# First-layer queries made inside the context loop, one chunk of 512 rows a turn

### What is the reference?

```python
x = x + tanh(g_xattn[0]) * L0_xattn(layernorm(x), ctx, ctx, fside, mask1, ...)
x = x + tanh(g_ffn[0])   * L0_ffn(layernorm(x), ...)
x = x + tanh(g_xattn[1]) * L1_xattn(layernorm(x), ctx, ctx, mask0, ...)
x = x + tanh(g_ffn[1])   * L1_ffn(layernorm(x), ...)
# in each attention, 16 heads of 8:
q = layernorm(x) @ wq + bq          # (16*256, 128)
k, v = ctx @ wk + bk, ctx @ wv + bv # (16*1601, 128)
logits = q k^T / sqrt(8); attn = softmax(masked logits) (* fside in layer 0)
out = attn @ v @ wo + bo
```

### What does the change do?

`queries_phase` becomes what `context_phase` was, with a chunk of the queries in each turn of two batches; `context_phase` now only keeps the names of its outputs. All of `x` is loaded behind the first context tiles, in eight transfers. In each turn VectorE measures the chunk's rows ahead of part (0,0) and normalises them ahead of part (0,1); TensorE turns them behind the values of (0,1) and projects them behind those of (1,0); VectorE scales ahead of (1,1), takes the first remainder behind that part's key remainders and the last one behind its values; ScalarE's root, copy and two roundings stand among its key steps. SyncE stores the chunk at the end of the turn. The two new PSUM tiles (a bank each) come from the value buffers, which shrink from two banks each to one: a batch's 13 value tiles now leave in seven groups of two, four in the first part and three in the second, where they left in four groups of up to four.

```diff
--- before.py
+++ after.py
@@ -175,6 +175,16 @@
 def context_phase(nc, kept, w, k_stack, v_rows):
+    kept["stacks"] = k_stack, v_rows
+def queries_phase(nc, kept, w, layer, x_rows, q_stack):
+    assert layer == 0 and NC == B // 2
+    ident = kept["ident"]
+    k_stack, v_rows = kept["stacks"]
@@ -187,7 +197,18 @@
         rest = [c.sb(f"rest{l}", [P, S2]) for l in range(2)]
         v_stage = c.sb("v_stage", [P, 2, 2, NG, KT, 32])
         k_ps = c.ps("k_ps", [P, 4, BANK])
-        v_ps = c.ps("v_ps", [P, 2, 4, 2 * P])
+        v_ps = c.ps("v_ps", [P, 2, 2, 2 * P])
+        wq, bq = c.sb("wq", [P, P]), c.sb("bq", [P, 1])
+        x_in, normed = c.sb("x_in", [P, NC, TPC, P]), c.sb("normed", [P, TPC, P])
+        stats, moments = c.sb("stats", [P, TPC, 6]), c.sb("moments", [P, TPC, 2])
+        deviation, inverse = c.sb("deviation", [P, TPC]), c.sb("inverse", [P, TPC])
+        x_t, scaled, q_rest = c.sb("x_t", [P, CH]), c.sb("scaled", [P, CH]), c.sb("q_rest", [P, CH])
+        q_part = c.sb("q_part", [P, 3, CH], BF16)
+        t_ps, q_ps = c.ps("t_ps", [P, BANK]), c.ps("q_ps", [P, BANK])
+        x_loaded, stats_made, moments_made, var_made, root_made, inverse_made, normed_made = (
+            c.sem(n) for n in ("x_loaded", "stats_made", "moments_made", "var_made", "root_made", "inverse_made", "normed_made"))
+        turned, x_t_made, q_made, scaled_made, q_high_made, q_rest_made, q_mid_made, q_low_made, q_stored = (
+            c.sem(n) for n in ("turned", "x_t_made", "q_made", "scaled_made", "q_high_made", "q_rest_made", "q_mid_made", "q_low_made", "q_stored"))
         weights_in, zeroed = c.sem("weights_in"), c.sem("zeroed")
         ctx_in = [c.sem(f"ctx_in{s}") for s in range(2)]
         k_made, v_made = c.sem("k_made"), c.sem("v_made")
@@ -195,7 +216,9 @@
         v_out = c.sem("v_out")
         k_stored = [c.sem(f"k_stored{s}") for s in range(2)]
         v_stored = [c.sem(f"v_stored{s}") for s in range(2)]
-        VC = -(-KT // 4)
+        VK = 2
+        VC = -(-KT // VK)
+        V_OF = (range(0, VC // 2 + 1), range(VC // 2 + 1, VC))
         kview = k_ps[:].rearrange("p a b -> p (a b)")[:, 0:S2]
         HALVES = ((0, 2 * BANK), (2 * BANK, S2))
@@ -209,6 +232,16 @@
                     sp.dma_start(bv[:, l * P:(l + 1) * P], w[f"bv{l}"].partition_broadcast(P)).then_inc(weights_in, 16)
                 for s in range(2):
                     sp.dma_start(ctx_t[:, s, :], w["ctx_t"][s]).then_inc(ctx_in[s], 16)
+                sp.dma_start(wq[:], w["wq0"]).then_inc(weights_in, 16)
+                sp.dma_start(bq[:], w["bq0"]).then_inc(weights_in, 16)
+                for n in range(NC):
+                    sp.dma_start(x_in[:, n], x_rows[n * TPC:(n + 1) * TPC].rearrange("j p d -> p j d")).then_inc(x_loaded, 16)
+                def store_queries(i):
+                    sp.wait_ge(q_low_made, i + 1)
+                    at = slice(i * CH, (i + 1) * CH) if isinstance(i, int) else bass.ds(i * CH, CH)
+                    for t, (qp, _) in enumerate(TERMS):
+                        sp.dma_start(q_stack[0, :, t * DH:(t + 1) * DH, at], q_part[:, qp]).then_inc(q_stored, 16)
                 def store_keys(b, s, l, first):
@@ -236,11 +269,13 @@
                         with sp.Else():
                             store_keys(b, s, 1, 0)
                             store_values(b, s, 1, 0)
+                    store_queries(i)
                 looped(sp, 0, B // 2, two_batches)
                 for s in range(2):
                     sp.wait_ge(k_stored[s], B // 2 * 2 * 3 * 16)
                     sp.wait_ge(v_stored[s], B // 2 * 2 * 16)
+                sp.wait_ge(q_stored, NC * NTERM * 16)
             @block.gpsimd
             def _(pool):
@@ -259,7 +294,17 @@
             @block.tensor
             def _(pe):
-                pe.wait_ge(weights_in, 8 * 16)
+                pe.wait_ge(weights_in, 10 * 16)
+                def turn_x(i):
+                    pe.wait_ge(normed_made, i + 1)
+                    for j in range(TPC):
+                        last = nc.tensor.transpose(t_ps[:, j * P:(j + 1) * P], normed[:, j], ident[:])
+                    last.then_inc(turned, 1)
+                def project(i):
+                    pe.wait_ge(x_t_made, i + 1)
+                    nc.tensor.matmul(q_ps[:], wq[:], x_t[:], start=True, stop=True).then_inc(q_made, 1)
                 def two_batches(i, _):
                     for s in range(2):
@@ -272,19 +317,40 @@
                                 for n0, n1 in KCUTS[2 * h:2 * h + 2]:
                                     last = nc.tensor.matmul(kview[:, n0:n1], wk[:, l, :], ctx_t[:, s, n0:n1], start=True, stop=True)
                                 last.then_inc(k_made, 1)
-                            for v in range(2 * l, 2 * l + 2):
+                            for v in V_OF[l]:
                                 pe.wait_ge(v_out, held(b * VC + v - 1))
-                                for kt in range(4 * v, min(4 * v + 4, KT)):
-                                    last = nc.tensor.matmul(v_ps[0:width(kt), v % 2, kt % 4, :],
+                                for kt in range(VK * v, min(VK * (v + 1), KT)):
+                                    last = nc.tensor.matmul(v_ps[0:width(kt), (s * VC + v) % 2, kt % VK, :],
                                                             ctx_t[:, s, kt * P:kt * P + width(kt)], wv[:], start=True, stop=True)
                                 last.then_inc(v_made, 1)
+                            if (s, l) == (0, 1):
+                                turn_x(i)
+                            if (s, l) == (1, 0):
+                                project(i)
                 looped(pe, 0, B // 2, two_batches)
             @block.scalar
             def _(act):
-                act.wait_ge(weights_in, 8 * 16)
+                act.wait_ge(weights_in, 10 * 16)
+                def root(i):
+                    act.wait_ge(var_made, i + 1)
+                    nc.scalar.activation(deviation[:], deviation[:], ACT.Sqrt).then_inc(root_made, 1)
+                def copy_x(i):
+                    act.wait_ge(turned, i + 1)
+                    nc.scalar.copy(x_t[:], t_ps[:]).then_inc(x_t_made, 1)
+                def highest(i):
+                    act.wait_ge(scaled_made, i + 1)
+                    act.wait_ge(q_stored, i * (NTERM * 16))
+                    nc.scalar.copy(q_part[:, 0], scaled[:]).then_inc(q_high_made, 1)
+                def middle(i):
+                    act.wait_ge(q_rest_made, i + 1)
+                    nc.scalar.copy(q_part[:, 1], q_rest[:]).then_inc(q_mid_made, 1)
                 def two_batches(i, ends):
                     for s in range(2):
@@ -295,8 +361,16 @@
                             for h, (n0, n1) in enumerate(HALVES):
                                 act.wait_ge(k_made, (b * 2 + l) * 2 + h + 1)
                                 nc.scalar.activation(part[s][l][0][:, n0:n1], kview[:, n0:n1], ACT.Identity, bias=bk[:, l:l + 1]).then_inc(high_made, 1)
+                            if (s, l) == (1, 0):
+                                copy_x(i)
+                            if (s, l) == (1, 1):
+                                highest(i)
                             act.wait_ge(rest_made, (b * 2 + l) * 2 + 2)
                             nc.scalar.copy(part[s][l][1][:], rest[l][:]).then_inc(mid_made, 1)
+                            if (s, l) == (0, 0):
+                                root(i)
+                            if (s, l) == (1, 1):
+                                middle(i)
                         if not ends:
                             act.wait_ge(v_made, b * VC + VC)
@@ -306,157 +380,77 @@
             @block.vector
             def _(dve):
-                dve.wait_ge(weights_in, 8 * 16)
+                dve.wait_ge(weights_in, 10 * 16)
                 dve.wait_ge(zeroed, 1)
+                def measure(i):
+                    dve.wait_ge(x_loaded, NC * 16)
+                    for j in range(TPC):
+                        last = nc.vector.bn_stats(stats[:, j], x_in[:, one(i), j].rearrange("p a d -> p (a d)"))
+                    last.then_inc(stats_made, 1)
+                    dve.wait_ge(stats_made, i + 1)
+                    dve.nop(nofuse=True)
+                    for j in range(TPC):
+                        last = nc.vector.bn_aggr(moments[:, j], stats[:, j])
+                    last.then_inc(moments_made, 1)
+                    dve.wait_ge(moments_made, i + 1)
+                    nc.vector.tensor_scalar(deviation[:], moments[:, :, 1], EPS, None, ALU.add).then_inc(var_made, 1)
+                def normalise(i):
+                    dve.wait_ge(root_made, i + 1)
+                    nc.vector.reciprocal(inverse[:], deviation[:]).then_inc(inverse_made, 1)
+                    dve.wait_ge(inverse_made, i + 1)
+                    for j in range(TPC):
```

(65 more changed lines are left out.)

### What did one profiled run look like?

How to read it: one execution, slowest core, us unless ns; L and a number is a source line. 1 busy time by engine, 2 the same in 40 slices (tenths; PEclk the granted TensorE clock), 3 DMA queues, 4 the chain that set the end, 5 groups by cost and what they waited for, 6 DMA issues and landing times. The chain is left out here.

```text
span 2958.9 us, 78585 instructions
## 1 busy us (share of the span) xinstructions
PE 2513.8 (85%) x30119; PEld 1677.8 (57%) x30119; DVE 2247.4 (76%) x4695; ACT 2025.5 (68%) x2825; POOL 1585.5 (54%) x984
## 2 busy tenths in 40 slices
PE   6982499999999999999999999648852999999365
PEld 4651277777777777777777777538730233333165
DVE  4764589989889889889888998566664887774465
ACT  3552589999898988989988999417741466666121
POOL 3550577777777777777777777237721010010064
PEclk9995699999999999999999999859975799999678
DMA  5994633233423343334323331211144433320413
GB/s 185 311 291 115 121 85 90 72 79 80 96 69 77 77 96 78 73 83 87 79 69 85 86 83 34 84 49 51 52 121 107 68 68 68 63 52 20 122 40 90
DMA packets 286242, 270.36 MB, mean 91 GB/s; under 512 B 74552, under 2 KB 263576, under 8 KB 285848
## 3 DMA queue, kind: packets, MB, share of 16 engines
q1 hardware_dynamic: 273648, 238.06, 33.0%
q0 software_dynamic: 7168, 14.69, 1.7%
q10 hardware_dynamic: 5056, 12.61, 1.3%
HBM read 189.15 MB, written 75.52 MB: 89 GB/s over the span
## 5 line engine op out<-in xcount | busy, mean ns | idle before, releaser
L1099 POOL TENSOR_TENSOR attention_prob<-attention_prob,attention_side 128x1024 f32<-128x1024 f32 x512 | 1118.9, 2187 | 364.9 <-ACT attention_prob L1192 364.6
L1230 DVE CUSTOM_DVE_ANT_0 attention_prob<-attention_s_ps,attention_away 128x1602 f32<-128x1602 f32 x512 | 935.2, 1827 | 170.5 <-PE attention_s_ps L1142 121.0
L1192 ACT ACTIVATE attention_prob<-attention_prob,attention_lowest 128x1602 f32<-128x1602 f32 x512 | 837.0, 1635 | 129.1 <-DVE attention_lowest L1230 124.8
L1152 PE MATMUL attention_t_ps<-ident,attention_prob 128*128 128x128 f32 (+1 forms) x6656 | 864.4, 278 | 21.5 <-POOL attention_prob L1099 9.1
L1152 PEld LDWEIGHTS attention_t_ps<-ident,attention_prob 128*128 128x128 f32 (+1 forms) x6656 | 716.4, 141 | 218.4 <-issue 179.3
L1203 ACT COPY attention_turned_sb<-attention_t_ps 128x512 f32<-128x512 f32 x1024 | 542.6, 580 | 66.4 <-PE attention_t_ps L1152 66.2
L1166 PE MATMUL attention_o_ps<-attention_turned_sb,attention_values 128*8 128x128 f32 x13312 | 459.1, 273 | 0.0
L1245 DVE TENSOR_TENSOR attention_turned_sb<-attention_t_ps,attention_side_t 128x512 f32<-128x512 f32 (+1 forms) x640 | 426.9, 684 | 20.9 <-PE attention_t_ps L1152 20.9
L1166 PEld LDWEIGHTS attention_o_ps<-attention_turned_sb,attention_values 128*8 128x8 f32 x13312 | 311.7, 89 | 77.0 <-ACT attention_turned_sb L1203 53.5
L837 DVE CUSTOM_DVE_ANT_0 attention1late_waste<-attention1late_a_ps,attention1late_away 128x449 bf16<-128x449 f32 x512 | 298.1, 624 | 57.0 <-PE attention1late_a_ps L709 53.7
L800 ACT ACTIVATE attention1late_prob<-attention1late_b_ps 128x1024 f32<-128x1024 f32 (+1 forms) x256 | 262.1, 1024 | 115.7 <-PE attention1late_b_ps L740 109.0
(11 more groups left out here) (236 smaller groups left out, 2604.3 us busy)
## 6 DMA issues: line engine op xcount, KB each, us to landing
attention_mask<-in_mask SPq DMA_DIRECT2D x32, 800.5 KB, 6.0
k_stack<-context_part SPq DMA_DIRECT2D x48, 400.2 KB, 6.2
attention_side<-in_side SPq DMA_DIRECT2D x32, 512.0 KB, 3.9
v_rows<-context_v_stage SPq DMA_DIRECT2D x16, 832.0 KB, 5.7
attention_values<-v_rows SPq DMA_DIRECT2D x64, 208.0 KB, 2.5
attention_queries<-q_stack SPq DMA_DIRECT2D x64, 192.0 KB, 4.6
context_ctx_t<-in_ctx_t ACTq DMA_DIRECT2D x14, 800.5 KB, 7.7
attention_keys<-k_stack SPq DMA_DIRECT2D x64, 150.2 KB
```

The costliest lines, as they stand in the source:

```text
L1099: nc.gpsimd.tensor_tensor(prob[:, n % NSLOT, 0:GT * P], prob[:, n % NSLOT, 0:GT * P], side[:, qt], ALU.mult).then_inc(weighted, 1)
L1152: last = nc.tensor.transpose(t_ps[0:m, bank, j * P:(j + 1) * P], prob[:, (step * HG + j) % NSLOT, kt * P:kt * P + m], ident[:])
L1192: nc.scalar.activation(prob[:, n % NSLOT], prob[:, n % NSLOT], ACT.Exp, bias=lowest[:, u:u + 1], scale=-1.0, accum_out=total[:, u:u + 1]). ...
L1230: nc.vector.tensor_tensor_reduce(prob[:, n % NSLOT].rearrange("p (a k) -> p a k", a=2), s_ps[:, :, 0:HALF], away[:, qt].rearrange("p (a k) ...
```

### What were the times without the change?

| what | value |
| --- | --- |
| three runs, us | 2958.94, 2962.87, 2963.72 |
| median, us | 2962.87 |
| the profiled execution: its own time, us | 2961.28 |
| the profiled execution: span of the profile, us | 2958.9 |
| busy: TensorE, VectorE, ScalarE, GpSimd, us | 2513.8, 2247.4, 2025.5, 1585.5 |
| mean granted clock of TensorE | 0.919 |

### What did the forecast say?

The prediction took TensorE to bound the context phase. Its terms, -73 + 42 + 14 + 6 + 6 + 5 = 0, gave 2964 us, no change, with a range of 2940 to 2992.

### What happened to the run time?

Slower: a run takes 0.6% more time than it did.

The changed kernel takes 2977.47 us (median of four runs, 2974.49 to 2982.3), the kernel before 2960.9 us beside it: a ratio of 1.006, with a 95% interval from 1.0045 to 1.0075, so slower by 0.6%, inside the stated range and above its likeliest case. The profiled execution took 2982.3 us, its span is 2980.3 us.

What follows compares the result with a forecast made beforehand.

Steps and rivals of the forecast that it cites:

- Leaving out the queries phase: Between context and attention phases: the queries phase's load, chain and barrier go, saving 73.2 us, all on the path.
- the shrunken value buffers: Context loop: TensorE fills both smaller buffers in 1.7 us, then waits for VectorE; 2.65 us a batch, 42 us in all.
- VectorE's other query steps fit into its waits for keys: Context loop: VectorE's query steps other than the first remainder fill time it spends waiting for keys, adding nothing.
- The forecast's way to slower: Context loop: TensorE at half clock, turns about 48 us instead of 30, about 3105 us; any slowing over 0.2% had chance 0.37.
- TensorE's added matmuls: Context loop: a turn's four transposes and its projection add about 1.75 us to TensorE, 14 us in all.
- The first remainder's delay: Context loop: VectorE's first query remainder delays the value evictions by 0.7 us a turn, 6 us in all.
- The start: Start of the context loop: the first remainder waits for all of x, about 6 us.
- The end: End of the context loop: the last turn's query stores stand alone, about 5 us.

### Why the prediction came out 13 us low

The change moved the making of the first layer's queries from a phase of its own into the context loop, and shrank TensorE's value buffers in PSUM to make room. It was forecast at 2964 us, no change, with a range of 2940 to 2992; it measured 2977.47 us against 2960.9, 0.6% slower. That lies inside the range, but by a path that the prediction did not name: a cost of 22 us that it had put at nothing, of which other terms that it had set too high took back about a third.

**The main cause of the outcome.** Leaving out the queries phase saves 73.2 us; what came into the loop costs 91.0 us. The largest part of that is the shrunken value buffers, 42 us, which was forecast. The part that turns a draw into a loss was not: VectorE's last remainder of each chunk (the subtraction that makes the third bf16 part of the queries) is held by GpSimd's subtraction on the keys and takes 3.00 us instead of 0.68. With that one operation reading PSUM instead of SBUF, the kernel took 2956.45 us, 0.9995 of the kernel before (0.9977 to 1.0013), and the attention phase began 22.3 us earlier; with the operation moved to GpSimd, the kernel took 2958.63 us, 0.9998 of it (0.9982 to 1.0013).

**The step that failed: "VectorE's other query steps fit into its waits for keys".** The prediction put these steps at nothing. At the durations of the queries phase they do fit: in the run with one of its operands in PSUM, where the last remainder takes 0.68 us, VectorE was done with it and with the next chunk's measurement 0.17 us before ScalarE let it go on. But those durations were taken where GpSimd was idle. In the loop GpSimd subtracts for 3.23 us behind every part, just when the last remainder's turn comes. The operation ends 0.54 us after GpSimd's does; the next part's key remainder, behind it in VectorE's order, starts 1.85 us late, and TensorE's wait for a value buffer in that part is 2.96 us instead of 1.10. The Trainium skill's page "SBUF — State Buffer", section "SBUF: two separate sides", states that a VectorE operation with two SBUF inputs and a GpSimd operation that reads SBUF exclude each other, the later one blocking fully. The traces agree for this pair: 3.00 us with two SBUF operands, 0.68 us with one of them in PSUM, beside the same subtraction.

**The forecast's way to slower was the right kind, and much too large.** It named the clock: TensorE, no longer always busy, at half its clock in the whole loop, about 3105 us. The clock did fall, behind that wait of about 3 us in five of the seven turns after the first, but each fall cost 1.7 us: a turn of two batches then took 33.45 us instead of 31.7. Filling the wait with unused matmuls kept the clock up in those places: the kernel took 2969.57 us, 8 us less, and the attention phase began 9.7 us earlier. So of the 22 us that hang on the held operation about 13 are the wait itself (seven turns of 1.86 us) and about 8.5 the clock (five falls of 1.7 us).

**What held.** The shrunken value buffers were put at 42 us from two durations, the time to fill two groups of two tiles against the moment VectorE begins to empty them; alone in the kernel before, the shrunken buffers moved the next phase by 42.3 us and the whole time by 39.8 us (1.0127, 1.0100 to 1.0154). The whole then rose less than the phase, because in that run the queries phase took 68.7 us instead of 73.2; why, was not tried. TensorE's added matmuls were put at 14 us and are about 10: the projection takes 0.86 us a turn and the four transposes 0.44 us, 1.3 us together where 1.75 was forecast. The first remainder's delay is 0.6 us a turn, as forecast (0.7): the wait in that part is 1.70 us against 1.10. The start was put at 6 us and is about 6.5 (the second part's keys come 7.9 us later, of which 1.4 is the buffers' own wait). The end was put at 5 us and is 2.4: 15.0 us from the last value matmul to the attention phase, against 12.7 us from it to the queries phase before.

**The sum, to the start of the attention phase:** -73.2 + 42.3 + 10 + 5 + 6.5 + 2.4 + 22.3 = 15.3, against 17.8 measured. Most of the missing 2.5 us probably lies in the 42.3: in the run with the shrunken buffers alone the first key matmuls took 4.44 us against 5.78, and 11.6 us passed from the last value matmul to the next phase against 12.7, so inside the loop the buffers cost about 2.4 us more than the start of the next phase shows.

### What carries over to other kernels?

A duration measured where another engine is idle is not the duration beside it: before placing a VectorE operation in a loop, look in the timeline at what GpSimd does at that moment, and at whether both operands lie in SBUF. Work that is moved into a loop to hide may be paid for in the buffers it takes there; here that was the largest cost, and it could be read beforehand: compare the time to fill the smaller buffers with the moment their reader starts. An added wait on TensorE can cost more than its own length, because the matmuls behind it may run at the lower clock: here 1.86 us of added wait brought 1.7 us more in five turns of seven.

### What did the runs show of the hardware?

Not every VectorE operation is held by GpSimd. The value evictions (one PSUM operand, one SBUF operand) never took more than 0.43 us, beside its subtraction or without it, and the batch statistics took 0.86 us for four, beside it and without it. Operations on SBUF with one tensor operand were held too: the small addition to the variances took 0.52 us instead of 0.17 and ended as GpSimd did, at 129.24 against 129.21 us, and in the changed kernel the first of four normalisations could take 1.33 us instead of 0.33 (once from 243.94 to 245.27, with GpSimd's subtraction from 241.96 to 245.20):

```profile
L404 DVE TENSOR_SCALAR context_normed<-context_x_in,context_moments,context_inverse x32: 332/340/1333, 45.7 to 277.3; 128x128 f32 x24, 128x128 f32<-128x128 f32 x8
```

(durations in ns: least, median, longest). The clock's falls were not all behind the long wait: with the remainder on GpSimd it fell twice behind a wait of 1.70 us, and behind the same wait in other turns of that loop it did not. Which waits it falls behind was not settled here.
